# Two transformer layers on eight cores: the table that spreads the experts' weights is loaded after the second sequence's key rows have been moved

## The edit

GpSimd, before it issues the load of the table, also waits until both halves of the second sequence's key rows have landed in `k_alone[1]`.

```diff
                 clear(1)
 
                 pool.wait_ge(scoresT_psum, NH1)
+                for n in range(G1 // 2):
+
+                    pool.wait_ge(alone_ready[1][n], 16 * NALONE[1])
                 pool.dma_start(spread, a["spread"]).then_inc(spread_loaded, 16)
```

## The computation

```python
def _L1_attn_ref(x, W_qkv, b_qkv, W_out, b_out):      # x: 16 x 256 x 128
    H = 16; d = 8
    q, k, v = jnp.split(x @ W_qkv + b_qkv, 3, axis=2)
    ...
    energy = jnp.einsum('bqhe,bkhe->bqhk', q, k)
    attn = jax.nn.softmax(energy, axis=-1) / sqrt(E)
    out = jnp.einsum('bihv,bvhd->bihd', attn, v)
    ...
    return out @ W_out + b_out

def _L1_ffn_ref(...):                                 # 32 experts of width 64, the best 4 of each token
    weights, indices = _gate(xf, gw, gb)
    cw = jnp.zeros((T, E), xf.dtype).at[jnp.arange(T)[:, None], indices].add(weights)
    def body(y, p):
        w1e, b1e, w3e, b3e, w2e, b2e, we = p
        h = jax.nn.silu(xf @ w1e + b1e) * (xf @ w3e + b3e)
        return (y + we[:, None] * (h @ w2e + b2e), None)
    ...
```

## Baseline

| | before |
|---|---|
| time, median of 3 runs | 271.81 us (271.35 to 272.9) |
| profiled execution | 270.14 us, span of its slowest core 268.4 us |
| spans of the eight cores | 263.7 to 268.4 us |
| TensorE busy, mean granted clock | 242.4 us (90%), 0.962 |
| VectorE busy | 199.6 us (74%) |
| ScalarE busy | 148.3 us (55%) |
| GpSimd busy | 50.8 us (19%) |
| read from HBM | 19.53 MB |

### Profiler output for the unedited kernel

One profiled execution on the slowest core, in us unless ns is written; L12 is line 12 of the kernel. 1 busy time (PEld: TensorE's weight loads), 2 busy tenths in 40 slices (PEclk: granted clock), 3 DMA queues, 4 the chain that ended last, 5 costly groups with the idle time before them and its releaser, 6 DMA issues.

```text
span 268.4 us, 5539 instructions; the slowest of 8 cores (263.7 to 268.4 us)
## 1 busy us (share of the span) xinstructions
PE 242.4 (90%) x1886; PEld 201.2 (75%) x1886; DVE 199.6 (74%) x661; ACT 148.3 (55%) x378; POOL 50.8 (19%) x82
## 2 busy tenths in 40 slices
PE   0999589989999879999999999988699999999995
PEld 0388457767768548999999888956475778999995
DVE  3568988999999994548588576375746799989852
ACT  1223648887886888724469434677234763363420
POOL 1244534474879110001000000000000000000000
PEclk9997959999999999999999999999957999999999
DMA  5994054002010899050000200440710000000000
GB/s 132 274 285 160 2 164 180 2 12 70 11 72 29 250 304 327 24 166 4 0 2 0 60 2 0 154 161 11 190 37 2 1 2 0 0 4 0 22 1 20
DMA packets 5937, 21.06 MB, mean 78 GB/s; under 512 B 1485, under 2 KB 2870, under 8 KB 5014
## 3 DMA queue, kind: packets, MB, share of 16 engines
q1 hardware_dynamic: 4686, 10.99, 14.1%
q0 software_dynamic: 864, 9.24, 10.3%
q10 hardware_dynamic: 360, 0.49, 0.7%
HBM read 19.53 MB, written 0.26 MB: 74 GB/s over the span
## 4 chain that ended last, share of the span: by engine, by line
PE 56%; DVE 24%; issue 7%; ACT 7%; DMA 4%; SPq 1%; POOL 0%; ACTq 0%; DVEq 0%
PE bank L642 10%; DVE probs L1288 7%; PE bank L475 7%; PE bank L477 5%; PE bank L476 5%; PE bank L480 5%; DVE nmax L1280 5%; PE bank L846 4%; PE bank L703 3%; PE bank L734 3%; DMA w_0l<-w_0h 2%; DVE rope_area L1226 2%; PE bank L748 2%; PE bank L492 2%; DMA aT_area<-in_lora_b 2%
## 5 line engine op out<-in xcount | busy, mean ns | idle before, releaser
L1007 ACT ACTIVATE h_area<-bank,b 128x256 f32<-128x256 f32 x64 | 25.3, 480 | 24.4 <-PE bank L642 15.4
L968 ACT ACTIVATE probs<-bank,nmax 128x256 f32<-128x256 f32 x64 | 29.8, 477 | 10.5 <-DVE nmax L1280 10.5
L1288 DVE TENSOR_SCALAR probs<-probs,rsums 128x256 f32<-128x256 f32 x64 | 31.6, 535 | 1.1
L642 PE MATMUL bank<-w,h_area 128*128 128x128 f32 x256 | 32.4, 278 | 0.0
L642 PEld LDWEIGHTS bank<-w,h_area 128*128 128x128 f32 x256 | 30.1, 192 | 1.1 <-issue 0.4
L1042 ACT ACTIVATE k_area<-bank,b 128x256 f32<-128x256 f32 x34 | 15.8, 475 | 22.2 <-PE bank L477 19.5
L475 PE MATMUL bank<-xT_l,w_h 128*128 128x256 f32 x88 | 26.6, 302 | 0.2
L477 PE MATMUL bank<-xT_h,w_h 128*128 128x256 f32 x88 | 25.4, 289 | 0.0
L480 PE MATMUL bank<-ident,probs 128*128 128x128 f32 x128 | 20.5, 291 | 4.5 <-DVE probs L1288 3.4
L1021 ACT ACTIVATE probs<-bank 128x512 f32<-128x512 f32 x32 | 17.6, 597 | 8.8 <-PE bank L734 8.8
L480 PEld LDWEIGHTS bank<-ident,probs 128*128 128x128 f32 x128 | 14.3, 145 | 9.5 <-DVE probs L1288 6.0
(11 more groups left out here) (208 smaller groups left out, 564.1 us busy)
## 6 DMA issues: line engine op xcount, KB each, us to landing
stage<-in_w SPq DMA_DIRECT2D x4, 544.0 KB, 5.2
w_h<-in_w POOLq DMA_DIRECT2D x1, 2176.0 KB, 17.0
stage<-in_w SPq DMA_DIRECT2D x4, 512.0 KB, 5.4
w<-in_w SPq DMA_DIRECT2D x1, 2048.0 KB, 13.4
w_0h<-in_w POOLq DMA_DIRECT2D x1, 2048.0 KB, 10.4
w_0l<-in_zeros POOLq DMA_DIRECT2D x1, 2048.0 KB, 10.2
wqkv<-in_zeros POOLq DMA_DIRECT2D x1, 1536.0 KB, 16.7
w<-in_w SPq DMA_DIRECT2D x1, 1088.0 KB, 13.6
```

Source lines behind the costliest of these rows:

```text
L642: mm = pe.matmul(bank[4 + ee % 2][:, t * D:(t + 1) * D], hT[:, (ee % 2) * 4 + c, t * P:(t + 1) * P], w2_0[:, 4 * (ee % E0) + c, :], start= ...
L968: act.activation(prob[:, i % 4, t, :], s_bank(i)[:, t * S:(t + 1) * S], ACT.Exp, bias=nmax[:, i % 4, t:t + 1], accum_out=psums[:, i % 4, t ...
L1007: act.activation(hT[:, c % 8, :], bank[n % 2][:, c % 2 * S:(c % 2 + 1) * S], ACT.Gelu, bias=b1_0[:, c % C0:c % C0 + 1]).then_inc(hid0_read ...
L1288: dve.tensor_scalar(prob[:, i % 4, t, :], prob[:, i % 4, t, :], rsums[:, i % 4, t:t + 1], None, ALU.mult).then_inc(prob_ready, 1)
```

## Measured

The kernel now needs 3.2% less time.

| | before | after |
|---|---|---|
| time, median | 272.1 us (271.35 to 272.9) | 263.42 us (262.13 to 263.58) |
| ratio | | 0.9676 (95% interval 0.9641 to 0.9712) |
| profiled execution | 270.14 us | 263.35 us |
| spans of the eight cores in it | 263.7 to 268.4 us | 258.1 to 261.6 us |
| granted clock of the cores in it | 0.960 to 0.968 | 0.980 to 0.987 |

The kernel is 8.7 us faster, 3.2%.

What follows compares the result with a forecast made beforehand. TensorE was taken to bound this stretch. Wait 2.5 us plus clock 4.6 us made 7.1 us, less 1.2 us given back on VectorE: 5.9 us gained, 265.9 us, range 263.7 to 269.3.

Steps and rivals of the forecast that it cites:

- The rows came late because of the table: Before the second sequence's transposed scores: the 1 MB table, issued between the eight row copies, delays them; without it 2.0 us each.
- the whole wait would go: TensorE ahead of the second sequence's first transposed scores: first four copies land near 190.5, before 192.1, saving 2.5 us.
- The clock would stay up: The 11.36 us behind the wait: without idle time TensorE's 11.03 us of work shrink to 6.4, 4.6 us less.
- A giveback of 1.2 us on VectorE: Behind the wait: VectorE's 5.66 us of work, squeezed into less than 7, returns about 1.2 us, an estimate.
- The feared loss: Second sequence's rows still about 2 us late, clock falls later: gain 0.5, loss about 1 us, 272.5 us; slower 0.02.

## Review

### Why the prediction had the mechanism right and the size wrong

**The main cause.** The gain comes from TensorE no longer standing still for 2 to 5 us ahead of the second sequence's transposed scores, and the larger part of it is the clock that this idle time had cost. With the table left at its old place and 24 useless matmuls in the idle time the kernel took 267.3 us instead of 272.3, with the clock at 1.00 (1.5% faster, 0.9 to 2.0%). With the change made and idle time of 1.5 to 2.5 us put back by two tiny copies it took 271.5 us instead of 263.4.

**The rows came late because of the table: right.** The prediction said that the 1 MB load, issued among the row copies, delayed them, and that the whole wait would go. A row copy took 3.8 to 6.3 us in the median of each core with the table beside it (6.3 in the profiled core 1) and takes 2.0 without, and the wait, 2.55 us in core 1 and 2.1 to 4.6 us over the cores, is gone. (The prediction placed the load behind the 6.1 us in which TensorE was busy; by its own rows the load was issued inside them. Nothing in the sum hangs on that.) The table needs to stay clear of the first four copies alone: with a wait for these only the kernel took 262.6 us. This agrees with the Trainium skill, "DMA: Bandwidth & Descriptors", section "Issuing engines are not separate DMA queues": loads begun by GpSimd and by SyncE run on the same 16 DMA engines and interleave. Here the table's own load gained as well, from 8.2 us in core 1 before to 5.0 in core 0 after.

**The clock would stay up: right.** It was 1.00 ahead of the wait, fell to 0.50 (1.2 GHz) in it or just after, and now stays at 1.00 (2.4 GHz). The Trainium skill, "TensorE: Matmul & The Clock Gate", section "HAM oscillation — how this bites in real kernels", describes the pattern: TensorE waits for a DMA, is throttled, and starts its next work at the low clock. The trace agrees in seven of the eight cores; in core 5 the clock fell 1.3 us after TensorE had begun to work again. By that section's rule a low stretch costs half its length; measured, about 10.2 us of low clock cost 4.0 us and about 20 us cost 7.0. The measurement decides. Two things make the difference in core 1: 0.75 us of its low stretch lay inside the wait, and the matmuls did not take twice as long at the low clock (four for the scores took 1.22 us, at the full clock 0.71 to 0.96). Idle time that TensorE had anyway took up little: 1.4 us before and 1.3 after.

**A giveback of 1.2 us on VectorE: mis-sized.** Wait and clock were put at 2.5 + 4.6 = 7.1 us for the profiled core, less 1.2. Measured on that core against the slowest one of the changed kernel it is 6.5 us, so 0.6 us was not gained, and for the reason just given: the clock was worth 4.0 us and not 4.6. VectorE took the compressed work (9.53 us busy in 10.3) and did not become the limit.

**One execution's core taken for the median: the step that failed.** The term that was mis-sized is the clock. It was put at 4.6 us, read from a core that kept the low clock for about 10.2 us, and subtracted from a median of 271.8 us. In a core with the longest low stretch it measured 7.0 us. For the low stretch has several lengths: about 6.8, 10.2 or 20 us in the 21 cores whose trace shows one (of the kernel before, of the one with the idle time put in, and of one with half of the table at its old place), and its length does not go with the length of the wait (after 1.70 us of wait it lasted 20 us, after 4.6 us it lasted 10.2). A core with the long one has a mean granted clock of 0.943, one with 10.2 us 0.961, one with 6.8 us 0.967 or 0.968. In the profiled execution of the kernel before no core was below 0.960, and it took 270.1 us. Of thirteen later executions of the same kernel twelve had two to five cores at 0.942 to 0.944, not the same ones each time, their slowest core was one of these in every case, and they took 270.8 to 274.0 us; the thirteenth had none and took 269.6. That these cores had the long stretch is inferred from their mean clock, since no trace of the kernel before holds one. With the idle time put in, a core with the long stretch needed 43.3 us from the first row copy to the first read of the table, where the changed kernel needs 34.0: 9.3 us, of them 2.3 wait and 7.0 clock. By the mean clocks that is about the price which the slowest core usually pays, and 8.7 us is what the change saved. Of the 2.8 us by which it saved more than was forecast, 0.6 come from the giveback and about 2.2 from the long stretch. The hint stood in the numbers before: the profiled execution's own 270.14 us lay below all three timed ones (271.35 to 272.9).

**The range,** 263.7 to 269.3 us around 265.9, was for the same reason 0.3 us too high at its low end: the kernel took 263.4 us. The feared loss, rows that land 2 us late for a reason of their own and a clock that falls later, did not come: the scores start without idle time in all eight cores, and the clock stays at 1.00 to the first read of the table. (Its own terms, 0.5 us gained and 1 us lost from 271.8, make 272.3 us and not 272.5.)

**What stays open.** Why a low stretch is short or long is not settled; once the wait was over, TensorE was busy through nearly the whole of it in either case. But the traces sort it, in all 21 cores, by the moment at which the clock fell. Where it fell 0.75 to 3.0 us before the end of the wait, the low clock lasted 10.2 us (12 cores). Where it fell in the last 0.6 us of the wait, it lasted about 20 us (5 cores). Where it fell after the wait, it lasted 6.8 us (4 cores). In the profiled execution of the kernel before no core was in the second group. No experiment moved the fall on purpose, so this is an order seen and not a cause shown.

### What to carry to other kernels

When TensorE waits some microseconds for a small copy, look for a large load that was issued beside it and is needed much later; holding the large one back until the small ones have landed cost nothing here, since the table landed near 199 us and was first read at 219.9. Price such a wait with the clock rows behind it, not by its own length: here waits of 2.3 and 2.4 us cost 9.3 and 6.4 us in two cores of one execution. Where eight cores run and the slowest counts, read the granted clock of all of them in several executions, since an effect that differs by core is paid at its worst.

### What the runs showed of the hardware that I had not expected

- The low clock can outlast the wait by far: after a wait of 1.70 us one core ran at 0.50 for about 20 us while TensorE was busy 22.05 of 22.1 us. Other cores were back at 1.00 after 6.8 us, all of it behind the wait.
- The outcome flips between small waits: 0.55, 0.93 and 0.98 us left the clock alone, 1.49 us (followed by 6.8 us of low clock) and all longer ones did not. So with half of the table out of the way, the slowest core was not measurably quicker.
- Useless work can pay: 3.14 us of matmuls that nothing reads made the kernel 4 to 5 us faster.
